# Narrow products placed side by side as tiles of one size, additions moved to VectorE in the last group, and a new order of work

### Which function is being tuned?

```python
xa = _ln(x, ln1_w, ln1_b)
sx = jnp.concatenate([state[:, 1:2] - xa[:, :1], xa[:, :-1] - xa[:, 1:]], axis=1)
xxx = jnp.tanh((xa + sx * maa_x) @ maa_w1).reshape(b, l, 5, DM)      # DM = 32
xxx = jnp.einsum('blfd,fde->blfe', xxx, maa_w2)
xm = xa[:, :, None] + sx[:, :, None] * (maa_stack + xxx)
xk, xw, xv, xr, xg = (xm[:, :, j] for j in range(5))
w = jnp.exp(-jnp.exp(time_decay + jnp.tanh(xw @ td_w1) @ td_w2))      # td_w1 is 256 x 64
r, k, v = xr @ Wr.T, xk @ Wk.T, xv @ Wv.T
g = jax.nn.silu(xg @ Wg.T)
# then: a scan over the 64 tokens with r, k, v, w; a norm by head; times g; Wo; a gated feed-forward
```

### What was edited?

Five things are changed.

- The fifth feature's 32 columns of `maa_w1` leave `lora_in` and go into `decay_in`, beside the two halves of `td_w1`, so that three products of 128x32 fill three column strips of one PSUM tile. One tanh of 96 rows replaces two of 32 and 64. The second-stage products of both (`td_w2` and the fifth `maa_w2`) share one step, `decay_out`, as two tiles of 64 rows; the lower one is padded with 32 rows of zeros.
- ScalarE computes one exponential that nobody reads (`init_exp`).
- In the last group the five additions `mix_add` run on VectorE, no longer on GpSimd, with a semaphore of their own.
- Six more `warm` products, all in the last group (seven in all stood in the list before, thirteen now).
- The order of the steps and the PSUM banks are new on every engine.

```diff
-WARM_FIRST, WARM = 5, 7
+WARM_FIRST, WARM = 5, 13
...
 def lora_in(_, n):
...
                 for k in range(HALF):
-                    mm(ps[:, 0:width(n)], w("maa_w1", k, 0, P), xl[:, k, cols(n)], k == 0, k == HALF - 1)
-                for k in range(HALF):
-                    last = mm(ps[DD:DD + DM, T:T + width(n)], w("maa_w1", k, P, P + DM), xl[:, k, cols(n)], k == 0, k == HALF - 1)
+                    last = mm(ps[:, 0:width(n)], w("maa_w1", k, 0, P), xl[:, k, cols(n)], k == 0, k == HALF - 1)
                 last.then_inc(s_xl_mm, 1)
 def mix(i, n):
...
-                else:
-                    ps = claim("mix4", n)
-                    for m in range(HALF):
-                        last = mm(by_half(ps, n)[:, m, :], w("td_w2", 0, m * P, (m + 1) * P, slice(DD, DD + DM)), lora_last[:, cols(n)])
-                    last.then_inc(s_mix_mm, 1)
 def decay_in(_, n):
...
                 for k in range(HALF):
-                    last = mm(ps[0:DD, 0:width(n)], w("td_w1", k, 0, DD), xm[:, 1, k, cols(n)], k == 0, k == HALF - 1)
+                    for c in range(0, DD, DM):
+                        mm(ps[c:c + DM, 0:width(n)], w("td_w1", k, c, c + DM), xm[:, 1, k, cols(n)], k == 0, k == HALF - 1,
+                           skip_group_check=True)
+                    last = mm(ps[DD:DD + DM, 0:width(n)], w("maa_w1", k, P, P + DM), xl[:, k, cols(n)], k == 0, k == HALF - 1,
+                              skip_group_check=True)
                 last.then_inc(s_td1_mm, 1)
 def decay_out(_, n):
                 until(s_td_ev, n + 1)
-                ps = claim("decay_out", n)
+                until(s_idle, 1)
+                ps = [claim("decay_out", n), claim("mix4", n)]
                 for m in range(HALF):
-                    last = mm(by_half(ps, n)[:, m, :], w("td_w2", 0, m * P, (m + 1) * P, slice(0, DD)), td_h[:, cols(n)])
-                last.then_inc(s_td2_mm, 1)
+                    for k, at in enumerate((slice(0, DD), slice(DD, P))):
+                        last = mm(by_half(ps[k], n)[:, m, :], w("td_w2", 0, m * P, (m + 1) * P, at), narrow[at, cols(n)])
+                        if m == HALF - 1:
+                            last.then_inc((s_td2_mm, s_mix_mm)[k], 1)
...
+            def init_exp(_, n):
+                act.wait_ge(s_idle, 1)
+                A(first_exp[:, :], result[:, 0, 0:1], ACT.Exp)
...
 def lora_out(_, n):
-                A(lora[:, cols(n)], bank("lora", n)[:, 0:width(n)], ACT.Tanh)
-                A(lora_last[:, cols(n)], bank("lora", n)[DD:DD + DM, T:T + width(n)], ACT.Tanh).then_inc(s_xl_ev, 1)
+                A(lora[:, cols(n)], bank("lora", n)[:, 0:width(n)], ACT.Tanh).then_inc(s_xl_ev, 1)
 def decay_tanh(_, n):
...
-                A(td_h[:, cols(n)], bank("decay_in", n)[0:DD, 0:width(n)], ACT.Tanh).then_inc(s_td_ev, 1)
+                A(narrow[0:DD + DM, cols(n)], bank("decay_in", n)[0:DD + DM, 0:width(n)], ACT.Tanh).then_inc(s_td_ev, 1)
...
+            def mix_add(i, n):        # VectorE, the last group alone
+
+                f = MIX_ORDER[i]
+                dve.wait_ge(s_mixed, MIX * n + i + 1)
+                v.tensor_tensor(tokens(xm[:, f]), tokens(xm[:, f]), xe[:, 0, :, 1:], ALU.add).then_inc(s_mix_last, 1)
```

The list of TensorE for the last group, from `wkv_out` of the group ahead to the scan's sums (`mix.4` is gone from it):

```diff
-    wkv_out.0.2 norm_turn.3.3 norm_turn.4.2 lora_in.0.3 mix.0.3 mix.4.3 ffn_key.0.2 kvr.0.3 decay_in.0.3 kvr.1.3 spread.0.3
-    decay_out.0.3 spread.1.3 spread.2.3 spread.3.3 kvr.2.3 ffn_gate.0.2 gate_in.0.3 wkv_sum.0.3
+    wkv_out.0.2 warm.5.0 warm.6.0 norm_turn.3.3 norm_turn.4.2 warm.7.0 lora_in.0.3 mix.0.3 ffn_key.0.2 kvr.0.3 decay_in.0.3
+    kvr.1.3 spread.0.3 decay_out.0.3 spread.1.3 spread.2.3 kvr.2.3 spread.3.3 ffn_gate.0.2 wkv_sum.0.3 gate_in.0.3
```

More of the change, by code:

```diff
@@ L91 @@
[L91 to L115, removed]
@@ L142 @@
-    normed.4.3 ffn_relu.0.3 ffn_relu.1.3 ffn_tanh.0.3""",
+    warm.0.0:0 warm.1.0:1 warm.2.0:0 warm.3.0:1 norm_turn.0.0:0 warm.4.0:2 key.0.0:1 query.0.0:0 norm_turn.0.1:2
+    scores.0.0:1345 scores_rest.0.0 key.0.1:2 value.0.0:3 query.0.1:4 probs_turn.0.0:2 probs_turn.1.0:3 weigh.0.0:25
+    weigh.1.0 probs_turn.2.0:3 probs_turn.3.0:4 weigh.2.0 weigh.3.0 scores.0.1:4310 scores_rest.0.1 attended_turn.0.0:5
+    key.1.0:2 attention_out.0.0:5 value.0.1:3 probs_turn.0.1:5 value.1.0:4 norm_turn.1.0:0 query.1.0:1 probs_turn.1.1:0
@@ new lines @@
+    scores.1.0:3526 scores_rest.1.0 probs_turn.2.1:0 weigh.0.1:17 probs_turn.3.1:3 weigh.1.1 weigh.2.1 weigh.3.1 key.1.1:6
+    probs_turn.4.0:1 attended_turn.0.1:7 weigh.4.0:14 attention_out.0.1:3 probs_turn.5.0:7 probs_turn.6.0:2 probs_turn.7.0:5
+    weigh.5.0 weigh.6.0 weigh.7.0 attended_turn.1.0:6 norm_turn.1.1:4 attention_out.1.0:1 query.1.1:4 value.1.1:1
+    scores.1.1:4652 norm_turn.2.0:7 scores_rest.1.1 mlp_up.0.0:3 mlp_up.1.0:4 mlp_up.2.0:7 mlp_down.0.0:4 mlp_up.3.0:7
+    mlp_down.1.0 mlp_down.2.0 mlp_down.3.0 norm_turn.0.2:7 probs_turn.4.1:2 probs_turn.5.1:1 probs_turn.6.1:4
@@ new lines @@
+    probs_turn.7.1:5 weigh.4.1:27 weigh.5.1 weigh.6.1 norm_turn.3.0:5 weigh.7.1 query.0.2:4 lora_in.0.0:5
+    attended_turn.1.1:7 mix.0.0:2163 attention_out.1.1:7 kvr.0.0:1 decay_in.0.0:7 kvr.1.0:1 decay_out.0.0:74 spread.0.0:13
+    norm_turn.2.1:6 value.0.2:7 kvr.2.0:6 mlp_up.0.1:3 key.0.2:6 mlp_up.1.1:1 mlp_up.2.1:4 mlp_up.3.1:6 mlp_down.0.1:1
+    mlp_down.1.1 bonus.0.0:7 scores.0.2:6432 scores_rest.0.2 wkv_sum.0.0:5 wkv_sum.1.0 wkv_sum.2.0 wkv_sum.3.0 gate_in.0.0:6
+    heads_turn.0.0:5 value.1.2:3 key.1.2:2 mlp_down.2.1 mlp_down.3.1 probs_turn.0.2:4 y_turn.0.0:7 weigh.0.2:45
@@ new lines @@
+    probs_turn.1.2:0 probs_turn.2.2:7 wkv_out.0.0:6 probs_turn.3.2:0 weigh.1.2 weigh.2.2 weigh.3.2 norm_turn.3.1:0
+    attended_turn.0.2:4 norm_turn.4.0:5 attention_out.0.2:0 lora_in.0.1:5 mix.0.1:0476 ffn_key.0.0:5 norm_turn.1.2:4
+    kvr.0.1:7 query.1.2:4 decay_in.0.1:7 scores.1.2:6021 scores_rest.1.2 spread.0.1:57 decay_out.0.1:64 ffn_gate.0.0:0
+    kvr.1.1:6 ffn_value.0.0:1 norm_turn.0.3:6 probs_turn.4.2:0 kvr.2.1:4 probs_turn.5.2:6 probs_turn.6.2:5 probs_turn.7.2:7
+    weigh.4.2:03 weigh.5.2 weigh.6.2 weigh.7.2 key.0.3:4 attended_turn.1.2:3 query.0.3:0 attention_out.1.2:3 value.0.3:0
@@ new lines @@
+    scores.0.3:4375 scores_rest.0.3 gate_in.0.1:6 bonus.0.1:3 norm_turn.2.2:4 wkv_sum.0.1:2 wkv_sum.1.1 mlp_up.0.2:7
+    mlp_up.1.2:3 mlp_up.2.2:4 mlp_down.0.2:3 mlp_up.3.2:4 wkv_sum.2.1 wkv_sum.3.1 mlp_down.1.2 heads_turn.0.1:2
+    probs_turn.0.3:5 mlp_down.2.2 mlp_down.3.2 probs_turn.1.3:6 probs_turn.2.3:5 probs_turn.3.3:4 weigh.0.3:63 weigh.1.3
+    weigh.2.3 weigh.3.3 y_turn.0.1:4 key.1.3:2 norm_turn.3.2:3 attended_turn.0.3:4 wkv_out.0.1:6 attention_out.0.3:4
+    value.1.3:6 lora_in.0.2:4 mix.0.2:3150 norm_turn.1.3:4 norm_turn.4.1:7 query.1.3:3 kvr.0.2:7 scores.1.3:3025
@@ new lines @@
+    scores_rest.1.3 spread.0.2:71 decay_in.0.2:3 kvr.1.2:0 kvr.2.2:5 probs_turn.4.3:3 decay_out.0.2:70 ffn_key.0.1:6
+    weigh.4.3:13 probs_turn.5.3:7 probs_turn.6.3:5 probs_turn.7.3:2 weigh.5.3 weigh.6.3 weigh.7.3 ffn_gate.0.1:2
+    attended_turn.1.3:1 attention_out.1.3:3 bonus.0.2:1 wkv_sum.0.2:3 gate_in.0.2:0 ffn_value.0.1:6 norm_turn.2.3:5
+    wkv_sum.1.2 mlp_up.0.3:7 mlp_up.1.3:5 mlp_up.2.3:4 wkv_sum.2.2 wkv_sum.3.2 mlp_down.0.3:1 heads_turn.0.2:3 mlp_down.1.3
+    mlp_up.3.3:6 mlp_down.2.3 y_turn.0.2:3 mlp_down.3.3 wkv_out.0.2:3 warm.5.0:1 warm.6.0:0 norm_turn.3.3:0 norm_turn.4.2:0
@@ new lines @@
+    warm.7.0:1 lora_in.0.3:3 mix.0.3:1064 ffn_key.0.2:3 kvr.0.3:1 decay_in.0.3:0 kvr.1.3:6 spread.0.3:14 decay_out.0.3:60
+    spread.1.3:13 spread.2.3:45 kvr.2.3:0 spread.3.3:36 ffn_gate.0.2:1 wkv_sum.0.3:5 gate_in.0.3:4 wkv_sum.1.3 warm.8.0:6
+    bonus.0.3:3 wkv_sum.2.3 wkv_sum.3.3 warm.9.0:3 heads_turn.0.3:3 warm.10.0:4 ffn_value.0.2:5 wkv_fold.0.3:46 y_turn.0.3:0
+    wkv_out.0.3 warm.11.0:5 norm_turn.4.3:5 warm.12.0:6 ffn_key_last.0.3:65 ffn_gate.0.3:4 ffn_value.0.3:56""",
+    "act": """
@@ new lines @@
+    norm.0.0 normed.0.0 norm.0.1 key_out.0.0 query_out.0.0 normed.0.1 key_out.0.1 probs_exp.0.0 value_out.0.0 probs_exp.1.0
+    probs_out.0.0 query_out.0.1 probs_out.1.0 probs_exp.2.0 probs_exp.3.0 probs_out.2.0 probs_out.3.0 attended.0.0
+    state_in.0.0 probs_exp.0.1 key_out.1.0 probs_out.0.1 norm.1.0 normed.1.0 probs_exp.1.1 value_out.0.1 query_out.1.0
+    probs_out.1.1 probs_exp.2.1 probs_exp.3.1 probs_out.2.1 probs_out.3.1 value_out.1.0 probs_exp.4.0 probs_out.4.0
+    attended.0.1 probs_exp.5.0 init_exp.0.0 probs_exp.6.0 probs_exp.7.0 probs_out.5.0 probs_out.6.0 probs_out.7.0
@@ new lines @@
+    key_out.1.1 norm.1.1 attended.1.0 normed.1.1 query_out.1.1 norm.2.0 normed.2.0 gelu.0.0 gelu.1.0 gelu.2.0 value_out.1.1
+    gelu.3.0 probs_exp.4.1 norm.0.2 probs_exp.5.1 probs_exp.6.1 probs_exp.7.1 normed.0.2 probs_out.4.1 probs_out.5.1
+    probs_out.6.1 probs_out.7.1 normed.3.0 lora_out.0.0 attended.1.1 kvr_out.0.0 query_out.0.2 decay_tanh.0.0 kvr_out.1.0
+    norm.2.1 decay_exp.0.0 normed.2.1 state_in.1.0 state_in.2.0 kvr_out.2.0 key_out.0.2 gelu.0.1 gelu.1.1 gelu.2.1
```

(113 more changed lines are left out.)

85 lines of the change are left out of this document (12 added, 73 removed).

### What did one profiled run look like?

How to read it: one execution, slowest core, us unless ns; L and a number is a source line. 1 busy time by engine, 2 the same in 40 slices (tenths; PEclk the granted TensorE clock), 3 DMA queues, 4 the chain that set the end, 5 groups by cost and what they waited for, 6 DMA issues and landing times.

```text
span 341.7 us, 6292 instructions
## 1 busy us (share of the span) xinstructions
PE 308.8 (90%) x2354; PEld 230.4 (67%) x2354; DVE 258.6 (76%) x533; ACT 166.1 (49%) x347; POOL 110.6 (32%) x117
## 2 busy tenths in 40 slices
...
GB/s 213 219 305 184 209 2 2 33 1 2 2 82 133 1 2 33 0 2 104 114 2 0 3 0 34 0 91 128 0 0 34 0 0 0 3 0 0 0 32 31
DMA packets 9261, 17.07 MB, mean 50 GB/s; under 512 B 2192, under 2 KB 5520, under 8 KB 8720
## 3 DMA queue, kind: packets, MB, share of 16 engines
...
## 4 chain that ended last, share of the span: by engine, by line
PE 55%; issue 21%; DVE 12%; ACT 6%; POOL 3%; POOLq 0%; DVEq 0%; ACTq 0%
PE bank L652 50%; PE bank L759 3%; PE bank L659 2%; DVE xm L1393 2%; DVE xr L1329 1%; DVE probs L1293 1%; ACT v_bd L1048 1%; ACT hT L990 1%; DVE stats L1234 1%; DVE probs L1282 1%; DVE row_max L1287 1%; POOL probs L1613 1%; POOL rstd L1592 1%; ACT probs L1058 1%; POOL xm L1630 1%
## 5 line engine op out<-in xcount | busy, mean ns | idle before, releaser
L652 PE MATMUL bank<-hT,W 128*128 128x256 f32 x224 | 52.7, 384 | 2.7 <-ACT hT L990 1.8
L652 PEld LDWEIGHTS bank<-hT,W 128*128 128x128 f32 x224 | 41.3, 190 | 11.6 <-ACT hT L990 6.4
L1430 DVE TENSOR_TENSOR_SCAN wkv<-dec,wkv 128x512 f32<-128x512 f32 x32 | 38.9, 1235 | 0.0
L652 PE MATMUL bank<-xm,W 128*128 128x256 f32 (+1 forms) x144 | 35.1, 387 | 0.0
L1630 POOL TENSOR_TENSOR xm<-xm,xe 128x512 f32<-128x512 f32 x20 | 24.4, 1239 | 30.8 <-DVE xm L1393 30.8
L652 PEld LDWEIGHTS bank<-xm,W 128*128 128x128 f32 (+1 forms) x144 | 25.6, 185 | 9.8 <-issue 5.6
L1613 POOL TENSOR_TENSOR probs<-probs,mask1b 128x512 f32<-128x512 f32 x16 | 21.5, 1370 | 31.6 <-DVE probs L1282 31.6
L1282 DVE TENSOR_TENSOR probs<-bank,mask 128x512 f32<-128x512 f32 x32 | 20.7, 683 | 12.5 <-PE bank L652 6.6
L652 PE MATMUL bank<-W,hidden 128*128 128x256 f32 x128 | 29.8, 381 | 0.0
L1587 POOL TENSOR_TENSOR rstd<-var_eps,minus_half 128x2 f32<-128x2 f32 x8 | 5.6, 694 | 72.8 <-DVE var_eps L1256 72.8
L652 PEld LDWEIGHTS bank<-W,hidden 128*128 128x128 f32 x128 | 23.9, 190 | 4.7 <-issue 0.8
...
## 6 DMA issues: line engine op xcount, KB each, us to landing
...
```

Source lines behind the costliest of these rows:

```text
L652: return nc.tensor.matmul(o, lhsT, rhs, start=start, stop=stop, **kw)
L1430: v.tensor_tensor_scan(line, lines(dec, n), line, 0.0, ALU.mult, ALU.add).then_inc(s_scanned, 1)
```

### How fast was the old version?

| | before |
|---|---|
| median of 3 runs | 345.85 us (343.77 to 347.55) |
| the profiled execution: its time, its span | 343.6 us, 341.7 us |
| TensorE busy | 308.8 us (90% of the span) |
| VectorE busy | 258.6 us (76%) |
| ScalarE busy | 166.1 us (49%) |
| GpSimd busy | 110.6 us (32%) |
| TensorE's granted clock, mean | 0.968 of full speed |

### What was expected?

TensorE was taken to bound the overlapped groups, and a chain through all engines the last group. Gains of 4 and 4 us were to bring 345.85 to about 338 us, range 331 to 345 us.

### Faster or slower?

Faster: a run takes 3.5% less time than it did.

The changed kernel takes 332.43 us (median of 4 runs, 331.45 to 333.29) against 345.82 us (343.77 to 347.55): 0.9651 of the time before, with a 95% interval of 0.9608 to 0.9693. It is faster by 3.5%. The profiled execution took 333.29 us; its span is 331.2 us, 10.5 us less than before.

A forecast was written before the change was run, and what follows sets the result against it.

The forecast's parts named there:

- TensorE bounds the overlapped groups: While the groups overlap: TensorE is the bound, 59.69 of 60 us busy at full clock, VectorE close behind at 53.40.
- the fifth feature becomes nearly free there: Overlapped groups: side by side, its products in decay_out and decay_in cost almost nothing; about 2 us per group, 6 in all.
- 3 to 5 us of it get through: Overlapped groups: of the 6 us freed on TensorE, 3 to 5 us shorten the time; 4 us entered the sum.
- VectorE's small reserve and the new waits: Overlapped groups: these limit the gain, letting only 3 to 5 of the 6 us through.
- the strongest risk: Overlapped groups: TensorE waits some 3 us each; with VectorE's end chain 3 us longer, about 350 us; slower by over 1%: 0.07.
- The term that was mis-sized: Last group, at the end of the kernel: 3 to 5 us off; 4 us entered the sum.
- 1.9 + 1.9 us: Last group: lora_in loses about 1.9 us of 3.92, the fifth feature's 1.91 us more shrinks by 1.9.
- the clock at perhaps 2 us: Last group's mixing: unread products ahead raise TensorE's clock from 0.53 and 0.70, worth perhaps 2 us over two windows.
- The additions on VectorE: Last group: somewhat shorter than on GpSimd, where three took 3.63 us, but delaying the scan's start a little.
- The unread exponential: One column that nobody reads; counted as nothing.

### Why was the prediction right in direction and short in size?

The main cause is a pair: the narrow products as tiles side by side free 5.5 us of TensorE's time between the first and the last group's lora_in (the product that begins a group's mixing), and the new order, with its PSUM banks, lets it through. With the narrow products apart in the new order the kernel took 341.98 us (0.9971 of the time before); with the tiles alone in the old order 339.92 us (0.9907); with both, and the rest of the change, 332.43 us (0.9651), each ratio to the kernel before as measured beside it. The second cause is the clock of the last group's mixing. By the traces, from the first lora_in to the end, the products apart cost the changed kernel 8.3 us, and the three unread products taken out 3.2 us.

- That TensorE bounds the overlapped groups and that the fifth feature becomes nearly free there, 2 us a group, held: TensorE's busy time fell by 5.6 us over three groups in the old order, 1.9 us each. The Trainium skill says in "TensorEngine Tiling (Array Packing)", section "Tiling Modes", that different tiles can load weights and multiply in parallel. The traces agree: the fifth feature's four records in a step of their own took 1.12 us before, and eight records, its own and the decay's on two row halves, took 1.13 us after.
- That 3 to 5 us of it get through held as a number (4.83 us), but not its reason. The prediction let VectorE's small reserve and the new waits take the rest, and held the new order and the shared banks for the strongest risk. It is the other way round: in the old order the tiles' 5.6 us became 4.9 us of new waits and only 0.7 us came off (1.1 us of these waits were for a shared bank, so the risk was real there); in the new order TensorE's idle time stayed at 7.7 us and the gain was 5.7 us against the same order with the products apart. Against the kernel before, TensorE's busy time fell by 4.9 us and 4.83 came off: nothing of it was lost. That the new order helps by standing other work ahead of the waits is argued from these idle times; order and banks were not tried one without the other.
- The term that was mis-sized is the last group's: 3 to 5 us were forecast, and the span from its lora_in to the end fell by 7.34 us (64.66 to 57.32 us). Within it the tiles were put at 1.9 + 1.9 us, read from records at half clock, and the clock at perhaps 2 us. Measured, it is the other way round: the tiles are worth 2.1 us from lora_in to the first scan where the clock is full with and without them (14.45 against 16.59 us in the new order). The kernel before with nothing but the three unread products is 5.2 us shorter there and took 339.13 us (0.9899): TensorE had been granted 0.50 of its clock, 1.2 of 2.4 GHz, for some 12 us, and lora_in, the mixing and the products behind it stood in those 12 us one after the other.
- Clock and tiles do not add up. From the last lora_in to the first scan the kernel before took 21.93 us, with the unread products alone 16.60, with the tiles alone 17.18, with both in the old order 15.58, and the changed kernel 14.45. With the tiles alone the clock fell too, but rose again between 284 and 286 us, and not between 288 and 290.
- What brings the clock down is only partly shown. The Trainium skill states in "TensorE: Matmul & The Clock Gate", section "Part 1: The HAM clock gate", that the clock is gated by how busy the engine has been recently. The rows ahead of the mixing agree: it fell after windows with 0.66 and 0.47 of 2 us busy, and did not fall with 1.53 and 0.44. But with the tiles and the same three products in the old order it fell all the same (0.72 of full speed from 274 to 280 us), and near 60 us it fell in some executions and not in others after the same busy times.
- The additions on VectorE were put at little either way, and that held. Back on GpSimd the kernel took 333.15 us, and the scan began 0.2 us later after the first mixing: no difference that the intervals separate.
- The unread exponential was put at nothing and was not tried by itself; in the changed kernel's trace it is one record of 0.19 us at 51.8 us, for which nothing waited. Nor were the three other added unread products tried, which stand among the scan's sums and around the turn of the heads. From the first scan to the end the change brought nothing net (42.73 to 42.87 us). The stretch from the first scan to the norm by heads became 1.26 us longer, and two rows hold most of it: behind the scan VectorE waited 0.80 us for TensorE, which had run without a break since 295.5 us, from 296 to 300 us at half clock, with an unread product in between; and the turn of the heads began 0.44 us after its operand was ready, behind another unread product (before the change 0.06 us). Behind it 1.1 us came back, most of it around the last norm, where the clock was 0.57 before (330 to 334 us) and 1.00 after.

The forecast of 338 us is thus too high by 5.6 us, inside the range of 331 to 345 us. The last group gave 7.34 us where 4 were put into the sum, and the overlapped groups 4.83 where 4 were: together 4.2 us of the 5.6. The rest lies between executions: the medians differ by 13.4 us, the two profiled spans by 10.5 us, of which the later start in one of them hides 1.67.
